# x through four staging buffers, and the keys and the context of pair 0 moved forward

**Profile.** One profiled execution on the slowest core, in us unless ns is written; L12 is line 12 of the kernel. 1 busy time (PEld: TensorE's weight loads), 2 busy tenths in 40 slices (PEclk: granted clock), 3 DMA queues, 4 the chain that ended last, 5 costly groups with the idle time before them and its releaser, 6 DMA issues. The chain is left out here.

```text
span 2146.4 us, 28790 instructions
## 1 busy us (share of the span) xinstructions
PE 1898.1 (88%) x9514; PEld 1537.4 (72%) x9515; DVE 898.9 (42%) x1793; ACT 635.6 (30%) x1170; POOL 603.3 (28%) x520
## 2 busy tenths in 40 slices
PE   2677989999999998997999989999889898899992
PEld 1343447888888876785779977888667897678881
DVE  8877611111111123646554546322465454562227
ACT  7622111111111120103634642221165265232210
POOL 0000213232323231204622104433364310064432
PEclk9999999999999999998998999999999799999996
DMA  2010402221312365424731100111157011011111
GB/s 57 1 48 24 133 0 89 75 102 73 107 65 76 112 243 146 136 83 120 202 123 35 54 21 1 40 40 40 38 132 218 27 55 54 1 40 40 40 48 48
DMA packets 75590, 160.31 MB, mean 75 GB/s; under 512 B 9867, under 2 KB 24901, under 8 KB 73707
## 3 DMA queue, kind: packets, MB, share of 16 engines
q1 hardware_dynamic: 75472, 158.80, 23.5%
HBM read 103.24 MB, written 55.53 MB: 74 GB/s over the span
## 5 line engine op out<-in xcount | busy, mean ns | idle before, releaser
L578 PE MATMUL ps<-yT,wslot 128*128 128x500 f32 (+1 forms) x576 | 207.8, 361 | 8.6 <-DVE xm L1779 3.6
L828 PE MATMUL ps<-g,adj 125*128 125x512 f32 (+1 forms) x800 | 191.9, 402 | 18.0 <-DVE o_gnn L975 14.5
L579 PE MATMUL ps<-yT,wslot 128*128 128x500 f32 (+1 forms) x576 | 206.2, 358 | 0.0
L580 PE MATMUL ps<-yT,wslot 128*128 128x500 f32 (+1 forms) x576 | 205.8, 357 | 0.0
L828 PEld LDWEIGHTS ps<-g,adj 125*128 125x128 f32 (+1 forms) x800 | 153.0, 192 | 57.0 <-DVE o_gnn L975 16.9
L1811 POOL TENSOR_TENSOR wslot<-mix_landing,wslot 128x512 fp32r<-128x512 f32 x96 | 128.3, 1368 | 212.3 <-ACT wslot L1471 212.3
L1816 POOL TENSOR_TENSOR hidT<-qpT,hidT 128x500 fp32r<-128x500 f32 (+1 forms) x96 | 103.2, 1078 | 189.6 <-DVE hidT L1642 189.6
L362 PE MATMUL ps<-key_hot,row_hot 125*125 125x500 bf16 x430 | 105.5, 384 | 46.5 <-DVE key_hot L333 36.3
L1535 ACT ACTIVATE qpT<-ps,layer_cols 128x500 f32<-128x500 f32 (+1 forms) x96 | 58.3, 610 | 288.6 <-PE ps L580 244.5
L578 PE MATMUL ps<-parts,w 128*128 128x500 f32 (+1 forms) x384 | 136.1, 355 | 6.1 <-DVE bl L947 6.1
L579 PE MATMUL ps<-parts,w 128*128 128x500 f32 (+1 forms) x384 | 136.1, 354 | 0.0
(11 more groups left out here) (274 smaller groups left out, 3719.8 us busy)
## 6 DMA issues: line engine op xcount, KB each, us to landing
mix_landing<-in_L_mix_W SPq DMA_DIRECT2D x16, 1024.0 KB, 5.2
qk_dram<-qk_parts SPq DMA_DIRECT2D x128, 125.0 KB, 2.4
g_dram<-staged SPq DMA_DIRECT2D x40, 256.0 KB, 2.0
u_dram<-staged SPq DMA_DIRECT2D x40, 256.0 KB, 2.0
g_in<-g_dram SPq DMA_DIRECT2D x40, 256.0 KB, 3.4
u_in<-u_dram SPq DMA_DIRECT2D x40, 256.0 KB, 2.7
k_stack<-qk_dram SPq DMA_DIRECT2D x8, 1250.0 KB, 6.5
q_stack<-qk_dram SPq DMA_DIRECT2D x8, 1250.0 KB, 8.4
```

Source lines behind the costliest of these rows:

```text
L578: nc.tensor.matmul(out, lhs_high, rhs_high, start=first, stop=False)
L579: nc.tensor.matmul(out, lhs_high, rhs_low, start=False, stop=False)
L580: return nc.tensor.matmul(out, lhs_low, rhs_high, start=False, stop=last)
L828: last = nc.tensor.matmul(m.ps[0:counts.shape[1], t % 2, :], counts if exact else counts.bitcast(F32), part if exact else part.bitcast(F32 ...
```

**Starting point.**

- median of 3 runs: 2150.23 us
- the profiled execution: 2148.25 us
- its span: 2146.4 us
- TensorE (PE) busy: 1898.1 us, 88%
- VectorE (DVE) busy: 898.9 us, 42%
- ScalarE (ACT) busy: 635.6 us, 30%
- GpSimd (POOL) busy: 603.3 us, 28%
- mean granted TensorE clock: 0.953 of full

**Task.**

```python
# graph part: 4 experts, each with two layers; x and the mixer's output are added to its result
h = relu((segment_sum(h[src], dst) * inv_deg) @ W_l + b_l + h @ W_r)
out = sum over the two chosen experts of gate * h
# mixer, 2 layers, 8 heads of 64, 256 random features, 1250 rows of 512
q, k, v = y @ Wq + bq, y @ Wk + bk, y @ Wv + bv
kp = ratio * (exp(k_scores - diag_k - max over all rows and features) + eps)
qp = ratio * (exp(q_scores - diag_q - max over features) + eps)
ctx = einsum('bhnm,bhnd->bhmd', kp, v)
d_inv = 1 / einsum('bhnm,bhm->bhn', qp, kp.sum(axis=2))
o = einsum('bhmd,bhnm,bhn->bhnd', ctx, qp, d_inv)
x = x + o @ Wo + bo                      # then a feed-forward block
# end
x = x + gnn(xn) + mixer(xn);  x = x + ffn(layernorm(x))
```

**Modification.** x has four buffers instead of one: the staging buffers that the stores of g and u used earlier. Its first four tiles are loaded during expert 0, the rest from the first steps of expert 1 on. In the mixer, 8 of the 10 key tiles of pair 0 are scored between the last 8 projections of the queries, the other 2 within v's first tile; pair 1 gets one tile of keys with each tile of v. The values of pair 0 are weighted tile by tile (tiles 0 to 5 together, behind v's tile 6), and its context is summed in the order of the tiles, behind v's tiles 7 to 9. The sum of v moves from GpSimd to VectorE, and the weighting follows it there. The diff's core:

```diff
+
+        def x_tile(t):
+            return staged[:, t // 2 % 2, t % 2]
...
                 def load_x(t):
-                    if t:
-                        sp.wait_ge(out_added, 1 * T + t)
+                    if t >= X_RING:
+                        sp.wait_ge(out_added, T + t - X_RING + 1)
                     for p0, p1 in ((0, EVEN), (EVEN, P)):
-                        sp.dma_start(x_tile[p0:p1], x[t * P + p0:t * P + p1]).then_inc(x_loaded, 16)
+                        sp.dma_start(x_tile(t)[p0:p1], x[t * P + p0:t * P + p1]).then_inc(x_loaded[t % X_RING], 16)
...
+                        if e == 0 and t >= T - X_RING:
+                            load_x(t - (T - X_RING))
                         if e == 1:
-                            if t >= 2:
-                                load_x(t - 2)
+                            if X_RING <= t + 1 < T:
+                                load_x(t + 1)
...
-                    if e == 1:
-                        for t in range(T - 2, T):
-                            load_x(t)
...
                             vec.drain()
-                            vec.wait_ge(x_loaded, 32 * (t + 1))
-                            nc.vector.tensor_tensor(o[:, t % 2, :], o[:, t % 2, :], x_tile[:], ALU.add)
+                            vec.wait_ge(x_loaded[t % X_RING], 32 * (t // X_RING + 1))
+                            nc.vector.tensor_tensor(o[:, t % 2, :], o[:, t % 2, :], x_tile(t), ALU.add)
...
-        EARLY_KEYS = [(j, t) for j in range(EARLY) for t in range(T)]
-        FIRST_KEYS, LAST_SLOT = 2 * K, T * K
+        FIRST_KEY = NQ + 4
+        KEYS_IN_QK = [[(0, n - FIRST_KEY)] if n >= FIRST_KEY else [] for n in range(2 * NQ)]
+        LATE = T - (2 * NQ - FIRST_KEY)
+        KEYS_IN_V = {(0, 2 * n + 1): [(0, T - LATE + n)] for n in range(LATE)}
+        KEYS_IN_V.update({(t, 1): [(1, t - 1 if t < 6 else t)] for t in range(1, T)})
+        KEYS_IN_V[5, 3] = [(1, 5)]
 
         def early_keys(t, k):
-            return [key for n, key in enumerate(EARLY_KEYS)
-                    if FIRST_KEYS + n * (LAST_SLOT - FIRST_KEYS) // len(EARLY_KEYS) == t * K + k]
+            return KEYS_IN_V.get((t, k), [])
 
         def keys_within(t):
             return [key for k in range(K - 1) for key in early_keys(t, k)]
 
         def key_bank(j, t):
-            return 6 + t % 2 if j < EARLY else (2, 5)[t % 2]
-
-        DIAG_BANK, V_BANK = (3, 2, 1), (0, 4)
...
+
+        WEIGH_AT, WEIGHED_FIRST = 6, 6
+        CONTEXT_TILES = {7: (0, 1, 2), 8: (3, 4, 5, 6), 9: (7,)}
+        WEIGHED = T - WEIGHED_FIRST + 1 + PAIRS - 1
+
+        def weighed(i, j, t):
+            return i * WEIGHED + (max(t - WEIGHED_FIRST + 1, 0) + 1 if j == 0 else T - WEIGHED_FIRST + 1 + j)
+
+        DIAG_BANK, V_BANK, TURNED_BANK = (3, 2, 1), (4, 5), 2
...
-                    store_parts(0, 2)
-                    for j in range(2):
-                        sp.wait_ge(qk_stored[j], stored(0, i))
-                        load_stack(0, j)
+                    store_parts(0, 2, range(2))
+                    sp.wait_ge(qk_stored[0], stored(0, i))
+                    load_stack(0, 0)
+                    store_parts(0, 2, range(2, K))
+                    sp.wait_ge(qk_stored[1], stored(0, i))
+                    load_stack(0, 1)
...
-                    if n >= 2:
-                        pe.wait_ge(k_exp, i * NT + (n - 1))
+                    if n >= 1:
+                        pe.wait_ge(k_exp, i * NT + (n if j == 0 else n - 1))
...
+                def first_context(i, t):
+
+                    if t == 0:
+                        pe.wait_ge(k_exp, i * NT + T)
+                    pe.wait_ge(v_weighted, weighed(i, 0, t))
+                    for c in range(4):
+                        last = nc.tensor.matmul(m.ps[:, 3, c * VW:(c + 1) * VW], kp[0][:, t, c * 128:(c + 1) * 128],
+                                                v[:, t, c // 2, :], start=(t == 0 and c == 0), stop=(t == T - 1 and c == 3))
...
+                                for j, s in KEYS_IN_QK[n]:
+                                    key_scores(i, j, s)
...
+                        for s in CONTEXT_TILES.get(t, ()):
+                            first_context(i, s)
                     pe.wait_ge(diag_copied, (i + 1) * DIAG_COPIES)
                     pe.wait_ge(v_ready, i * T + T)
                     query_scores(i, 0, 0)
                     query_scores(i, 0, 1)
-                    pe.wait_ge(v_sum_ready, i * (T - 1) + (T - 1))
+                    first_context(i, T - 2)
+                    pe.wait_ge(v_sum_ready, i + 1)
                     nc.tensor.matmul(m.ps[:, 4, 0:D], eps_rows[:], v_sum[:].rearrange("p h c -> p (h c)"), start=True, stop=True).then_inc(eps_summed, 1)
-                    for c in range(4):
-                        context_part(i, 0, c)
-                    pe.wait_ge(eps_context_ready, i + 1)
+                    first_context(i, T - 1)
...
+                            for j, s in KEYS_IN_QK[n]:
+                                key_features(j, s)
...
-                    key_weights(0)
+                        if t == WEIGH_AT - 1:
+                            key_weights(0)
...
+                            for j, s in KEYS_IN_QK[n]:
+                                key_maxima(j, s)
...
-                    def weigh_values(j):
-                        vec.wait_ge(k_weight_ready, i * PAIRS + (j + 1))
-                        nc.vector.tensor_tensor(v[:, :, 2 * j:2 * j + 2, :], v[:, :, 2 * j:2 * j + 2, :],
-                                                k_weight[:].unsqueeze(3).to_broadcast([P, T, 2, VW]), ALU.mult).then_inc(v_weighted, 1)
-                        vec.drain()
+                    def weigh_values(j, t0=0, t1=T):
+                        nc.vector.tensor_tensor(v[:, t0:t1, 2 * j:2 * j + 2, :], v[:, t0:t1, 2 * j:2 * j + 2, :],
+                                                k_weight[:, t0:t1].unsqueeze(3).to_broadcast([P, t1 - t0, 2, VW]), ALU.mult).then_inc(v_weighted, 1)
...
-                    vec.drain()
-                    key_offsets(0)
-                    vec.wait_ge(v_sum_ready, i * (T - 1) + (T - 1))
-                    weigh_values(0)
-                    vec.wait_ge(eps_summed, i + 1)
-                    nc.vector.tensor_copy(eps_context[:, :, 0:DH], m.ps[:, 4, 0:D].rearrange("p (h c) -> p h c", h=HEADS)).then_inc(eps_context_ready, 1)
-                    vec.drain()
+                        vec.drain()
+                        if t:
+                            last = nc.vector.tensor_tensor(v_sum[:], v[:, 0, :, 0:DH] if t == 1 else v_sum[:], v[:, t, :, 0:DH], ALU.add)
+                            if t == T - 1:
+                                last.then_inc(v_sum_ready, 1)
+                            vec.drain()
+                        if t == WEIGH_AT - 1:
+                            key_offsets(0)
+                        if t == WEIGH_AT:
+                            vec.wait_ge(k_weight_ready, i * PAIRS + 1)
+                            weigh_values(0, 0, WEIGHED_FIRST)
+                        if t >= WEIGH_AT:
+                            weigh_values(0, t, t + 1)
...
+                            if b == 0 and s == 0:
+                                vec.wait_ge(eps_summed, i + 1)
+                                nc.vector.tensor_copy(eps_context[:, :, 0:DH], m.ps[:, 4, 0:D].rearrange("p (h c) -> p h c", h=HEADS))
+                                vec.drain()
...
-                    for t in range(1, T):
-                        if t == 6:
-                            all_keys(0)
-                        pool.wait_ge(v_ready, i * T + t + 1)
-                        if t > 1:
-                            pool.wait_ge(v_sum_ready, i * (T - 1) + t - 1)
-                        pool.tensor_tensor(v_sum[:], v[:, 0, :, 0:DH] if t == 1 else v_sum[:], v[:, t, :, 0:DH], ALU.add).then_inc(v_sum_ready, 1)
+                    all_keys(0)
```

More of the change, by code:

```diff
@@ L584, in stage_experts @@
 def stage_experts(nc, m, x, Wl, bl, Wr, xn_dram, adj_dram, g_dram, u_dram, gnn_dram):
-    G_RING, U_RING = 4, 3
+    G_RING, U_RING, X_RING = 4, 3, 4
     NC3 = len(CHUNKS)
@@ L646, in stage_experts @@
         assert at_kp + 4 * K * D * 4 >= at_g + 2 * G_BYTES
-        x_row_tile = place("x_tile", [ROWS, D], F32, m.at_xm + T * D * 4)
-        x_tile = x_row_tile[0:P]
-        assert m.at_xm + T * D * 4 + D * 4 <= at_g
+        assert m.at_xm + T * D * 4 <= at_g
+        def x_tile(t):
+            return staged[:, t // 2 % 2, t % 2]
         bl1_loaded, bl1_turned, bl1_ready, bl2_loaded, bl2_used = (
@@ L659, in stage_experts @@
         staged_cleared = sem("staged_cleared")
-        adj_loaded, x_loaded = [sem(f"adj_loaded{n}") for n in range(PIECES)], sem("x_loaded")
+        adj_loaded, x_loaded = [sem(f"adj_loaded{n}") for n in range(PIECES)], [sem(f"x_loaded{n}") for n in range(X_RING)]
         g_loaded = [sem(f"g_loaded{n}") for n in range(G_RING)]
@@ L1097, in stage_mixer @@
```

(55 more changed lines are left out.)

**Outcome.** New time over old: 0.9772, so faster.

The changed kernel takes 2101.28 us (median of 4 runs, 2098.62 to 2104.4) against 2151.8 us (4 runs, 2143.36 to 2155.87): ratio 0.9772, 95% interval 0.9746 to 0.9798. It is 2.3% faster.

A forecast was written before the change was run, and what follows sets the result against it. TensorE was taken to set the pace where the change acts, its holes being the gain. 2150 - 15 (x) - 24 (12 us a layer: 7 + 3 + 2) = 2111 us; with slack 2113 us, range 2095 to 2134.

The forecast's parts named there:

- the slack that the forecast allowed for new waits: Whole kernel: a little slack for new waits, taking the summed 2111 us to the forecast 2113 us.
- x through four buffers: Expert 1's sum: 19 us lost on TensorE; four buffers filled ahead of the bulk load should win 15 us.
- a tile of u would still queue behind the bulk load: Experts' sums: a tile of u still waits behind xm's load, so 15 us was counted of the 19 lost.
- The context block: Each layer, behind v: pair 0's 80 matmuls take 17.2 us at half clock; spread, some 10 us, saving 7 us.
- the wait ahead of it: Each layer, before the context: TensorE waits 3.2 us for GpSimd's v sum; 3 us of it saved.
- Attention behind it: Each layer, what follows the context: 2 us of slow clock saved; other gains in attention expected to be cancelled.
- GpSimd's 12.3 us run: Bias additions to xm: attention, starting earlier, meets more of them, cancelling its other gains but not the 12 us a layer.
- Keys between the queries' projections: Mixer: moving key scores there adds no work; VectorE and ScalarE look able to carry it.
- The danger named: Both layers: VectorE stalls projections and v, GpSimd's run holds attention in full; near 2165 us, slower by over 0.5% 0.03.
- the other danger: Attention, starting earlier, may reach the maximum over all keys of pair 1 before GpSimd has it; no separate size.

**Why the prediction was right, and where its sizes were off.**

The main cause of the measured outcome, 50.5 us, is that TensorE no longer stands still and no longer runs at half clock (1.2 in place of 2.4 GHz) in two places: some 19 us of it at expert 1 and some 30 us in the mixer, by kernels with only one of the two parts (2132.83 and 2122.59 us against 2151.82). With the stop behind v put back and the context in one block the kernel took 2144.16 us. With the block kept and only 0.96 us left of the 5.17 us stop ahead of it, it took 2116.97 us, and 80 matmuls took 9.15 us and not 17.16. With the block spread over v's last tiles it took 2101.28 us, and the clock held through attention's first steps as well.

The forecast gain was 37 us (2150 to 2113), the measured one 50.5. Of the difference some 8 us lie in attention, 4 us in x (19.0 by the medians for a forecast of 15) and 2 us in the slack that the forecast allowed for new waits.

- **x through four buffers, forecast at 15 us.** Right in size by the trace, 4 us too small by the medians. The four experts' sums became 15.6 us shorter in the trace, and with this part alone the kernel went from 2151.82 to 2132.83 us (19.0 us). The forecast's reason was told in part: it named the bulk load of xm in the same queue. With that load moved to expert 2 and one buffer kept, the kernel took 2143.53 us and the sums won only 6 us of the 15.9; most of the rest was the buffer's round trip, 6.8 us a tile on VectorE against TensorE's 4.6. Of the 19 us that TensorE lost there, 14.5 were stops; the rest goes with the clock, 0.81 on average from 825 to 870 us, which the forecast didn't name. That a tile of u would still queue behind the bulk load was right: VectorE waited 8.5 us for it, and TensorE stopped for 2.9 us.
- **The context block, forecast at 7 us a layer, and the wait ahead of it, 3 us.** Right. From the layer's start to attention's first matmul layer 1 became 9.9 us shorter (151.0 to 141.1 us), and layer 2 9.5 us. For the block the clock was the reason, as forecast: 115 ns a matmul instead of 215.
- **Attention behind it, forecast at 2 us a layer in the sum.** This is the term that was mis-sized. From its first matmul to the end of the output product layer 1 won 5.9 us, 5.7 of them in the steps up to the first part of the next context (14.2 to 8.5 us). The forecast took the slow clock there as small, and thought that GpSimd's 12.3 us run would cancel whatever more there was, since attention starts earlier and would meet more of it. It met less where it matters: in the changed kernel the run starts 4.4 us behind attention's first matmul, in the kernel before 5.7 us ahead of it. It held VectorE's shift for 1.04 us where it had been 4.02, and the clock stayed full. Twice the 3.9 us that are missing is 8 us, the largest part of what the forecast fell short by.
- **Keys between the queries' projections, forecast as free.** Wrong in a small way, and hidden in the total: with x through four buffers and the work behind v as before, this move and what goes with it cost 11.3 us in two layers (2144.16 against 2132.83 us); by the traces v ends 2.9 us later in layer 1 and 3.8 us later in layer 2. It buys the early weights that the spread context needs.
- **The danger named, that GpSimd's run holds attention up.** It didn't happen here, but it is real: in the kernel with 64 context matmuls right behind v's last tile (2113.06 us) the run began 2.2 us ahead of attention's first matmul in layer 1, and one shift was held for 8.06 us. The maximum over all keys of pair 1, the other danger, was there in time: VectorE used it at 1116.96 us after an idle time of 0.16 us.

The Trainium skill, "TensorE: Matmul & The Clock Gate", section "HAM oscillation — how this bites in real kernels", puts the fall of the clock down to waits of TensorE. The kernel before agrees: the clock went from full to half between 1116 and 1118 us, and TensorE had stood still since 1115. Two kernels go beyond it, those with 72 and with 64 of the context's matmuls gathered behind v (2116.97 and 2113.06 us). In one layer of each the clock fell 7 to 9 us behind that solid run of 65-column matmuls, with no wait over 1.1 us in between; in the other layer it fell in or behind a longer wait, of 2.42 and 7.99 us. In both, GpSimd's run over xm also starts ahead of attention and TensorE waits more between its first steps (in the kernel of 2116.97 us it was busy for 1.68 of the 3 us ahead of the fall; in the changed kernel the emptiest 3 us have 1.96). Whether the gathering brings the clock down or these waits do stays open. The Trainium skill, "GPSIMD Engine Reference", section "Specifications", says that GpSimd shares its SBUF interfaces with VectorE, with contention for instructions with two SBUF inputs; the held shift reads two tiles in SBUF, and 4.02 and 8.06 us for a 0.16 us instruction agree.

**What to carry to other kernels.**

Price a stretch of TensorE work by the clock that the windows show for it, and go on pricing behind it: here, behind a 5 us stop, the next block took 8 us longer, and the steps after it ran slow too. Try narrow matmuls spread between wide ones before gathering them: the same 80 matmuls, gathered with at most 1 us of stop ahead of them, cost 12 to 16 us more in two layers, though these runs don't tell the gathering from the order in which GpSimd's run then meets attention. A buffer that is loaded again only after its use must be judged by its round trip against the pace of the engine it feeds, and a small load never belongs right behind a bulk load that it can't afford to wait for.

**What the runs showed of the hardware that was not expected.**

Once fallen, the clock didn't come back while TensorE worked without a pause on 80 matmuls of 65 columns: it stood at half for all 17 us of them in the kernel before (1120 to 1137 us) and again with the stop put back (1113 to 1130 us). In the kernel before it was back at 1141 us, after attention's wider matmuls had begun at 1137. Yet the same 80 matmuls ran at full clock where the clock was full at their start (9.15 us). A fall can also come late, 7 to 9 us behind the run of narrow matmuls, when other work is already under way. An instruction of VectorE that takes 0.16 us alone was held for 8.06 us by ten additions on GpSimd and ended with the last of them, at 1126.4 us; in the changed kernel, with the same additions running, it was held for 1.04 us, so a hold of this kind depends on a few microseconds of order.
